# Two-layer vision tower: other PSUM banks and another order in the state-space prologue, and the second layer's expert loads tied to the first layer's tiles

**Profile.** One profiled execution on the slowest core, in us unless ns is written; L12 is line 12 of the kernel. 1 busy time (PEld: TensorE's weight loads), 2 busy tenths in 40 slices (PEclk: granted clock), 3 DMA queues, 4 the chain that ended last, 5 costly groups with the idle time before them and its releaser, 6 DMA issues.

```text
span 528.3 us, 8260 instructions
## 1 busy us (share of the span) xinstructions
PE 390.0 (74%) x2525; PEld 259.7 (49%) x2554; DVE 381.6 (72%) x862; ACT 214.1 (41%) x492; POOL 249.3 (47%) x183
## 2 busy tenths in 40 slices
PE   2869628678787730497863798987899989999880
PEld 2856315444464520265542773346756656666550
DVE  1368878999999760186760536887799998998882
ACT  1665556337531020164541271241355454554440
POOL 0059157999997022037667687033067911111110
PEclk9979957999899965599995799998889999999995
DMA  8977401221000099311100744040482321111004
GB/s 254 271 268 267 162 0 44 85 93 40 26 16 0 17 409 451 98 44 44 52 19 24 193 147 120 1 165 1 121 335 82 96 80 42 35 35 35 26 19 113
DMA packets 27057, 57.18 MB, mean 108 GB/s; under 512 B 4608, under 2 KB 15904, under 8 KB 26656
## 3 DMA queue, kind: packets, MB, share of 16 engines
q1 hardware_dynamic: 16432, 43.84, 24.8%
q10 hardware_dynamic: 8288, 8.12, 5.7%
q0 software_dynamic: 2304, 4.80, 2.7%
HBM read 50.10 MB, written 10.42 MB: 115 GB/s over the span
## 4 chain that ended last, share of the span: by engine, by line
DVE 24%; PE 18%; DMA 10%; issue 8%; ACT 2%; POOL 2%; ACTq 1%; DVEq 1%; SPq 0%; POOLq 0%
PE ps L417 16%; DMA by_token<-big,tag_to 5%; DVE big L1477 4%; DVE ps L1471 4%; DVE big L1467 3%; DMA big<-sorted 2%; DVE big L1617 2%; DVE big L1479 2%; DMA big<-in_krow 1%; DMA sorted<-big,slot 1%; ACT big L1000 1%; POOL sorted L1160 1%; PE ps L644 1%; DVE big L1610 1%; DMA big<-by_token 1%
## 5 line engine op out<-in xcount | busy, mean ns | idle before, releaser
L417 PE MATMUL ps<-big 128*128 (+9 forms) x1381 | 261.0, 328 | 75.0 <-DVE big L1368 23.6
L417 PEld LDWEIGHTS ps<-big 128*128 128x128 bf16 (+4 forms) x1409 | 143.7, 114 | 156.5 <-issue 56.6
L1173 POOL DMA_INDIRECT by_token<-big,tag_to x28 | 28.1, 1002 | 125.0 <-DVE big L1442 78.0
L1137 POOL TENSOR_TENSOR big<-big 128x1536 bf16<-128x1536 f32 (+3 forms) x34 | 71.3, 2096 | 27.5 <-DMA big<-in_ex 20.2
L1190 POOL TENSOR_TENSOR big<-big 128x1152 f32<-128x1152 f32 x23 | 60.3, 2623 | 24.5 <-ACT big L962 10.9
L1368 DVE TENSOR_TENSOR_SCAN big<-big,ps 128x576 f32<-128x576 f32 x48 | 64.9, 1352 | 5.2 <-ACT big L949 1.0
L417 PE MATMUL ps<-big,ident 128*128 128x288 f32 x192 | 60.0, 441 | 1.2 <-DVE big L1401 1.2
L949 ACT ACTIVATE big<-big,negA 128x280 f32<-128x280 f32 x96 | 42.5, 516 | 31.5 <-DVE big L1368 31.5
L994 ACT ACTIVATE big<-ps 128x512 bf16<-128x512 bf16 x87 | 51.8, 595 | 5.8 <-PE ps L644 5.7
L1025 ACT ACTIVATE ps<-ps 128x256 f32<-128x256 f32 x63 | 23.2, 368 | 65.0 <-PE ps L417 58.2
L1146 POOL TENSOR_TENSOR big<-land 64x768 bf16<-64x768 f32 (+1 forms) x34 | 43.0, 1266 | 2.8
(11 more groups left out here) (157 smaller groups left out, 427.0 us busy)
## 6 DMA issues: line engine op xcount, KB each, us to landing
big<-in_ex SPq DMA_DIRECT2D x9, 768.0 KB, 7.7
land<-in_ex SPq DMA_DIRECT2D x18, 384.0 KB, 3.2
big<-in_ex SPq DMA_DIRECT2D x9, 576.0 KB, 9.1
big<-in_ex SPq DMA_DIRECT2D x8, 512.0 KB, 4.7
land<-in_ex SPq DMA_DIRECT2D x16, 256.0 KB, 2.7
big<-sorted ACTq DMA_DIRECT2D x31, 129.0 KB, 2.1
big<-in_ex SPq DMA_DIRECT2D x8, 384.0 KB, 5.9
sorted<-in_blank SPq DMA_DIRECT2D x1, 2709.0 KB, 26.1
```

The costliest lines, as they stand in the source:

```text
L417: return nc.tensor.matmul(o_, l, r, start=start, stop=stop)
L1137: link(PV.tensor_tensor(wpair[L][:, e, lo:hi, 0], wf32[L][:, e, lo:hi], wpair[L][:, e, lo:hi, 1], ALU.subtract))
L1173: PV.indirect_dma_start(out=by_token[L], out_offset=bass.IndirectOffsetOnAxis(ap=tag_to[:, par:par + 1], axis=0), in_=tl[L].ot[:, par, :], ...
```

**Old kernel.**

| what | value |
|---|---|
| three runs | 526.42, 530.92, 533.0 us (median 530.92) |
| profiled execution | 530.16 us, span 528.3 us |
| busy share | PE 74%, DVE 72%, POOL 47%, ACT 41% |
| chain that ended last, by line | PE L417 16%, DMA by_token<-big,tag_to 5%, DMA big<-sorted 2%, POOL by L1160 1% |
| granted TensorE clock over the span | 0.898 |

**Task.**

```python
h = rms(rms(patches) @ W_proj + b)                       # tokeniser
h = h + state_space(layernorm(h))                        # in-projection, 4-tap convolution, silu, scan over 36 steps, 16 states
h = h + top1_experts(layernorm(h)).astype(bf16) * prob   # 8 experts, hidden 512
h = h + attention(layernorm(h))                          # 12 heads
h = h + shared(layernorm(h)) + top2_experts(layernorm(h))# 8 experts, hidden 768, and one shared
# in the state space, per channel d and state s:
dt = softplus(x @ W_dt + b_dt);  state = state * exp(dt * A) + dt * x * B[t];  y[t] = sum_s state * C[t]
```

**Change tried.** In the prologue ScalarE, after it copied a projection to the padded buffer, also writes the last tap and the bias back into the projection's own PSUM bank; VectorE adds three taps there instead of computing four in another bank. Banks are dealt out anew. ScalarE copies the raw time steps of channels 1 and 2 to SBUF. The second half's split of B and C and its time steps come later among the scans, and C is spread two rows at a time. The patch matmuls run in two halves of their contraction instead of two halves of the tokens. Each of the six early expert loads of the second layer now waits for a tile of the first layer; GpSimd leaves the sixth expert's split for the attention part.

```diff
-        x_banks = [4, 0, 1, 5, 2, 3]
+        x_banks = [6, 7, 4, 5, 2, 3]
@@ sync
-            sp.wait_ge(sem("mo_mm"), NT)
             for e in range(early):
+                sp.wait_ge(sem("tx_mm0"), e + 2)
                 load_whole(1, e)
             clear(1)
@@ tensor
-                if v < 2:
-                    pe.wait_ge(sem("bc_split"), v + 1)
-                    pe.wait_ge(sem("dt_ready"), v + 1)
+                if v == 0:
+                    pe.wait_ge(sem("bc_split"), 1)
+                    pe.wait_ge(sem("in_z"), 2 * DC)
+                elif v == 1:
+                    pe.wait_ge(sem("xc_ready"), 2 * DC)
...
                 if u == 0:
-                    pe.wait_ge(sem("in_z"), 2 * DC)
+                    spread_b(1)
+                    pe.wait_ge(sem("dt_ready"), 1)
                     both_halves(1)
-                    spread_b(1)
+                    pe.wait_ge(sem("dt_min"), 3)
+                    pe.wait_ge(sem("dt_raw"), 1)
+                if u == 2:
+                    pe.wait_ge(sem("bc_split"), 2)
+                    pe.wait_ge(sem("dt_ready"), 2)
                     both_halves(2)
-                    pe.wait_ge(sem("dt_ready"), 3)
...
-                if u in c_units:
-                    for n in range(c_units.index(u) * QUAD, (c_units.index(u) + 1) * QUAD):
-                        spread_c(n)
+                c_of = c_units.index(u) * QUAD if u in c_units else None
+                if c_of is not None:
+                    spread_c(c_of)
+                    spread_c(c_of + 1)
                 if u >= LAG:
                     sum_states(u - LAG, 0)
                 if 0 < u < UNITS:
                     spread_b(2 * u + 1)
+                if c_of is not None:
+                    spread_c(c_of + 2)
+                    spread_c(c_of + 3)
@@ scalar
+                nc.scalar.activation(ps[:, x_banks[n], 0:TH], ps[:, x_banks[n], 0:TH], ACT.Identity,
+                                     bias=bconv[:, c:c + 1],
+                                     scale=wconv[:, c, CONV - 1:CONV]).then_inc(sem("in_x"), 1)
...
+            def keep_raw(c):
+                act.wait_ge(sem("dt_min"), c + 2)
+                if c == 2:
+                    act.wait_ge(sem("bc_split"), 2)
+                nc.scalar.activation(dtx[:, c, :].rearrange("p (n t) -> p n t", n=2), ps[:, 8 - 2 * c:10 - 2 * c, 0:TH],
+                                     ACT.Identity, bias=bdt[:, c:c + 1]).then_inc(sem("dt_raw"), 1)
...
             ln_exp(0)
-            ln_exp(1)
@@ gpsimd
-                if n < 2 * early:
+                if n < L0.tiles - 2:
                     split(1, n // 2, [n % 2])
@@ vector
             for v in range(2 * UNITS):
                 drive(v)
-                if v == 0:
+                if v == 1:
                     low_steps(1)
-                    split_bc(1)
-                    steps_of(1)
-                if v == 1:
                     low_steps(2)
                 scan(v)
                 if v == 1:
+                    split_bc(1)
+                if v == 2:
+                    steps_of(1)
+                if v == 4:
                     steps_of(2)
-                if v == 2:
+                if v == 5:
                     low_steps(3)
-                if v == 3:
+                if v == 7:
                     steps_of(3)
```

More of the change, by code:

```diff
@@ L149, in build @@
         dtx = carve(DC * T).rearrange("p (c t) -> p c t", c=DC)
-        bcm = dtx[0:96, 1, 0:T // 2].bitcast(BF16)
+        bcm = dtx[0:96, 2, 0:T // 2].bitcast(BF16)
         cb_at = o
@@ L288, in mo_bank @@
             if i < NT // 2:
-                return ps[0:TP, 4 + i // 2, i % 2 * 256:i % 2 * 256 + D]
+                return ps[0:TP, 6 + i // 2, i % 2 * 256:i % 2 * 256 + D]
             return ps[0:TP, i - NT // 2, 0:D]
@@ L329, in _ @@
             for n in range(2):
-                sp.dma_start(xT[:, :, n * TH:(n + 1) * TH], a["xT"][:, :, n * TH:(n + 1) * TH]).then_inc(
-                    sem(f"ld_xT{n}"), 16)
+                k = slice(n * (PK // 2), (n + 1) * (PK // 2))
+                sp.dma_start(xT[:, k, :], a["xT"][:, k, :]).then_inc(sem(f"ld_xT{n}"), 16)
                 m = slice(n * (NT // 2), (n + 1) * (NT // 2))
@@ L436, in _ @@
             pe.wait_ge(sem("wg_ready"), 1)
[L437 to L442, removed]
+            for n in range(2):
+                pe.wait_ge(sem(f"ld_xT{n}"), 16)
+                for i in range(NT):
+                    for k in range(n * (PK // 2), (n + 1) * (PK // 2)):
+                        last = mm(ps[0:TP, i, 0:D], xT[:, k, i * TP:(i + 1) * TP], wp[:, k, :], k == 0, k == PK - 1)
+                    if n == 1:
+                        last.then_inc(sem("tok_mm"), 1)
             pe.wait_ge(sem("ld_ident"), 16)
@@ L463, in bc @@
             def bc(k, hf):
-                return mm(ps[0:96, 1 + 2 * hf, 0:TH], wbc[:, k, :], half(xc[:, k, :], hf), k == 0, k == DC - 1)
+                return mm(ps[0:96, 6 - 2 * hf, 0:TH], wbc[:, k, :], half(xc[:, k, :], hf), k == 0, k == DC - 1)
             def time_steps(m, k, hf):
-                return mm(ps[:, 2 * hf if m == 0 else 2 + 2 * m + hf, 0:TH], wdt[:, k, m * P:(m + 1) * P],
-                          half(xc[:, k, :], hf), k == 0, k == DC - 1)
+                bank = 7 - 2 * hf if m == 0 else 8 - 2 * m + hf
+                return mm(ps[:, bank, 0:TH], wdt[:, k, m * P:(m + 1) * P], half(xc[:, k, :], hf), k == 0, k == DC - 1)
             def both_halves(m):
@@ L476, in _ @@
             for n in range(2 * DC):
[L477 to L481, removed]
+                ge(pe, sem("in_z"), n - 1)
+                in_project(DC + n // 2, n % 2, n % 2)
             pe.wait_ge(sem("ld_proj"), 64)
-            pe.wait_ge(sem("in_x"), 2 * DC)
             for hf in range(2):
                 for k in range(DC):
-                    pe.wait_ge(sem("xc_ready"), DC * hf + k + 1)
+                    pe.wait_ge(sem("xc_ready"), (2, 4)[hf] if k == 0 else DC * hf + k + 1)
                     last = bc(k, hf)
@@ L515, in spread_c @@
                     pe.wait_ge(sem("cb_ready"), n - 1)
-                spread(4 + n % 2, NS + s, hf).then_inc(sem("c_mm"), 1)
+                spread(6 + n % 2, NS + s, hf).then_inc(sem("c_mm"), 1)
             def sum_states(u, part):
@@ L528, in sum_states @@
                 for j in (2 * part, 2 * part + 1):
-                    last = mm(ps[:, 6 + g % 2, 0:TH], ident[:, :], work[:, u % WORK, j, :],
+                    last = mm(ps[:, 4 + g % 2, 0:TH], ident[:, :], work[:, u % WORK, j, :],
                               q == 0 and j == 0, q == NQ - 1 and j == QUAD - 1)
@@ L550, in _ @@
                 if u == 0:
-                    pe.wait_ge(sem("in_z"), 2 * DC)
+                    spread_b(1)
+                    pe.wait_ge(sem("dt_ready"), 1)
                     both_halves(1)
-                    spread_b(1)
+                    pe.wait_ge(sem("dt_min"), 3)
[3 more added lines that the diff above has]
+                    pe.wait_ge(sem("dt_ready"), 2)
                     both_halves(2)
-                    pe.wait_ge(sem("dt_ready"), 3)
                 if u == LAG:
-                    pe.wait_ge(sem("dt_ready"), DC + 1)
-                if u in c_units:
-                    for n in range(c_units.index(u) * QUAD, (c_units.index(u) + 1) * QUAD):
-                        spread_c(n)
+                    pe.wait_ge(sem("dt_min"), 4)
+                    pe.wait_ge(sem("dt_raw"), 2)
+                c_of = c_units.index(u) * QUAD if u in c_units else None
+                if c_of is not None:
+                    spread_c(c_of)
+                    spread_c(c_of + 1)
                 if u >= LAG:
@@ L884, in padded @@
                 nc.scalar.activation(xpad[:, c, hf * HB:(hf + 1) * HB, CONV - 1:],
-                                     ps[:, x_banks[n], 0:TH].rearrange("p (b t) -> p b t", b=HB),
-                                     ACT.Copy).then_inc(sem("in_x"), 1)
+                                     ps[:, x_banks[n], 0:TH].rearrange("p (b t) -> p b t", b=HB), ACT.Copy)
+                nc.scalar.activation(ps[:, x_banks[n], 0:TH], ps[:, x_banks[n], 0:TH], ACT.Identity,
+                                     bias=bconv[:, c:c + 1],
+                                     scale=wconv[:, c, CONV - 1:CONV]).then_inc(sem("in_x"), 1)
             def x_silu(n):
                 act.wait_ge(sem("conv_done"), n + 1)
-                nc.scalar.activation(half(xc[:, n % DC, :], n // DC), ps[:, 6 + n % 2, 0:TH],
+                nc.scalar.activation(half(xc[:, n % DC, :], n // DC), ps[:, x_banks[n], 0:TH],
                                      ACT.Silu).then_inc(sem("xc_ready"), 1)
@@ L894, in z_silu @@
                 act.wait_ge(sem("in_mm"), 2 * DC + n + 1)
-                nc.scalar.activation(half(zs[:, n // 2, :], n % 2), ps[:, 4 + n % 2, 0:TH],
+                nc.scalar.activation(half(zs[:, n // 2, :], n % 2), ps[:, n % 2, 0:TH],
```

(57 more changed lines are left out.)

**Outcome.** The kernel now needs 2.0% more time.

The changed kernel took 541.3 us (median of four runs, 539.5 to 542.7) beside 531.8 us for the kernel before (median of four). The ratio of their runs is 1.0195, 95% interval 1.0129 to 1.0262 (the two medians alone give 1.018). It is slower by about 9.4 us, where 520 us was forecast.

What follows compares the result with a forecast made beforehand. VectorE was taken to pace the scan's start, and a chain through two DMAs the first layer's sort. The sum was 530.9 - 5.5 (scan) - 5.5 (sort, less traffic beside the tiles), about 520 us, range 508 to 529.

Steps and rivals of the forecast that it cites:

- the start of the scan: First multiply to end of tenth scan on VectorE: about 7 us of waits, of which 5 to 6 us come back.
- the sort: First layer's sort: last scatter and first tile's load fall to about 2.3 and 2.1 us, 11.8 us gone.
- the traffic beside the tiles: First layer's tiles: bulk bytes beside them slow four or five scatters by 2 to 2.5 us each, 9 us charged.
- its gain at the other end of the stage: Last tile's place no longer waits for a 2.77 us split; with the sort's 11.8 us, 14.6 us in all.
- The way to end slower: First eight tiles each pay 5 us beside loads and clearing, 40 against 20 saved: 550 us; chance of slower 0.05.

**Why the prediction was wrong.**

The forecast was 520 us and faster; the change made the kernel slower, 541.3 us against 531.8.

**The main cause.** A small copy on VectorE that the change moved now waits for GpSimd, and that cost 18.3 us: with the order kept and the copy written as two copies of one column, which wait for nothing, the changed kernel went from 541.3 to 523.0 us. With the moved line put back alone it took 530.4 us. The step of the prediction that failed is its sum: it had terms for the start of the scan, the sort and the traffic beside the tiles, and put this line, which its diff left out, at nothing. The line moves the copy of a tile's tags (two numbers per token: its destination and its weight) in the first expert layer from after the tile's first chunk to after its second. There the copy meets GpSimd's scatter of a finished tile, which is followed at once by a split of up to 2.76 us on GpSimd (a pass over the second layer's weights). Five of the twelve copies started 0.41 to 0.52 us behind such a scatter and ended only with the split: 3.27 to 3.38 us for two numbers per partition, which otherwise take 0.17 us. The twelve copies took 17.8 us instead of 5.9. ScalarE, whose next load waits for the copy, waited 25.4 us for the tags, but 20.0 us of such waits are there with the short copies too, so this sum is not what the copies cost. In the kernel before, the same line alone gave five runs from 530.7 to 541.4 us (median 538.2) beside 531.2 us without it, which points the same way and leaves the size open.

The Trainium skill, "SBUF — State Buffer", section "Who interferes with whom", says that a VectorE copy in a two-port mode and a GpSimd instruction exclude each other for the whole instruction, and that the one issued first goes first. The trace agrees with the exclusion: the copy at 258.40 us ended 0.03 us after the split. It does not show the order, for by their recorded starts that copy began 0.48 us before the split that it ended with. Which mode the copies ran in no run shows.

**The second cause.** The prediction charged the bulk traffic beside the tiles 9 us, as four or five slower scatters of 2 to 2.5 us each. The place was wrong, and that the size came out near the 7.5 us measured is luck. The scatters' median time to landing went only from 2.3 to 2.5 us. But TensorE stood 8.1 us for one tile's load, beside the 2.7 MB clearing of the second layer's sorted buffer, which is queued behind the six expert loads. With the clearing issued during the scan the changed kernel took 533.8 instead of 541.3 us. With both repairs, single columns and the early clearing, it took 515.7 us, 25.6 us less: the two causes add, and with both repaired the changed kernel is 3% faster than the kernel before.

**The sort.** The prediction had the last scatter and the first tile's load fall from 16.2 us to about 4.4 us when the burst of loads is held back. That was right: from the last scatter's issue to TensorE's first work on the tile it is 4.5 us instead of 16.3. So was its gain at the other end of the stage: the last tile's scatter back no longer waits for a 2.76 us split, and starts 1.3 us instead of 4.0 us after the one ahead of it. But the gain was then spent by the traffic beside the tiles. With the single-column copies, the paced loads gave 523.0 us and the burst 519.6; only the paced loads with the clearing out of the way did better, 515.7 us.

**The start of the scan.** The prediction counted about 7 us of waits from VectorE's first multiply to the end of its tenth scan, and expected 5 to 6 us of them back from the new order and from raw time steps in SBUF; the tenth scan came 1.0 us earlier. The waits did fall, from 7.0 to 3.8 us. What the sum left out is that VectorE's work in the same stretch grew by 2.9 us: the three time-step products took 6.4 us instead of 3.8, and the three maxima ahead of them 2.6 instead of 2.1. A product reads two SBUF operands, and with the raw steps in SBUF two of the maxima do so as well. One product took 1.91 us and one 3.07 us instead of 0.76, and one maximum 1.33 us instead of 0.73; each of them ended 0.6 us after the GpSimd product beside it. The kernel before had this once, a product of 2.63 us that ended 0.62 us after GpSimd's. That the work grew is read from the trace alone; no run took the SBUF copies out. The same section of the Trainium skill says that a VectorE instruction with two SBUF inputs contends with a GpSimd instruction that reads SBUF; these ends agree with it.

**The way to end slower.** It was given as eight tiles that each pay 5 us beside loads and clearing. TensorE stood 8.1 us for one tile's load and 2.1 us for another's; for the rest after the first it did not stand at all. The way that came true was one condition in VectorE's order, which the prediction did not count among its ways.

**What to carry to other kernels.**

Price every hunk of a change, also the one-line ones. Before an instruction is moved in an engine's order, look at what GpSimd does at the new place: a small copy on the path, put right behind a scatter and a long GpSimd operation, can take that operation's length. Copies of this kind may be written one column at a time, and bulk clearing belongs into a stage in which no short load is waited for. When loads are paced, see what is queued behind them.

**What the runs showed of the hardware that was not expected.**

- In the three runs with the moved line and two-column copies (the changed kernel, the one with the clearing early, and the kernel before with the line), all 15 copies from SBUF to SBUF that started 0.14 to 0.25 us behind a GpSimd scatter took 0.17 us, and all 12 that started 0.41 to 0.52 us behind one took 3.27 to 3.38 us and ended 0.02 to 0.04 us after the split that followed. One-column copies took 0.14 or 0.15 us at 0.39 to 0.60 us behind a scatter, and also in the middle of a split.
- Less waiting made the time worse. In the kernel before, VectorE waited 12.9 us in all for scatters to land, and that wait put its tag copies near the end of the split: none took over 1.12 us there. With one-column copies the changed order does better: with everything else as in the changed kernel it took 523.0 us, where the old order with the two-column copy took 530.4. No run has the old order with one-column copies, so how much of that is the order is not shown.
- TensorE's clock was lower where it stood. Over 229 to 277 us of the kernel before, the granted clock was 1.00; in the changed kernel it was 0.59 from 240 to 252 us, of which TensorE was busy for 2.9 us, so part of the stretch ran at the lower of the two levels, 1.2 GHz. After 3.16 us of idling, eleven matmuls took 3.03 us, where eleven took 1.78 us shortly before:

```profile
223.12 1.78 PE L417 MATMUL ps<-big 128*128 x11
...
228.29 3.03 PE L417 MATMUL ps<-big 128*128 x11 [3.16 <-ACT big L1018]
```
